# Three-layer gated block on one core: new orders within the steps, stack loads behind the first shift row, three stack loads a batch

### What does this kernel compute?

```python
# x: 32 batches x 256 rows x 256 features; ctx: 32 x 120 x 256; 16 heads of 16
x = x + tanh(g_xattn[0]) * cross_attention(layernorm(x), ctx, ctx, mask0)   # scores clipped
x = x + tanh(g_ffn[0])   * cell(layernorm(x))                               # recurrence over the 32 batches:
#     c = sigmoid(x wf + c uf) * c + sigmoid(x wi + c ui) * tanh(x wc + c uc);  h = tanh(x wo + c_final uo)
x = x + tanh(g_xattn[1]) * group_attention(layernorm(x), ctx, ctx, group_prob, mask1)
x = x + tanh(g_ffn[1])   * (self_attention(xn) + mixture_of_8_experts_top2(xn)),  xn = layernorm(x)
```

### What does the change do?

High parts are stored twice, and the DRAM layout is parity, part, feature, so that a batch's stacks come with three loads in place of eight. In layers two and three the loads also wait until the first half of batch m's shift rows has been moved. On TensorE, ScalarE, VectorE and GpSimd the functions of a step stand in a new order in all three layers. The functions themselves are otherwise the same, and GpSimd's load of the group probabilities waits for a later event. Cut to its core:

```diff
-        q_d = [... [B, 2, BOTH, PAIRS * S] ...]
+        q_d = [... [B, 2, 3, HD, PAIRS * S] ...]
+        IN_Q, IN_K = ((0, 2), (1,)), ((0, 1), (2,))
...
-            def store_parts(L, n, part, hl, ready, dst, N):
+            def store_parts(L, n, part, hl, ready, dst, N, copies):
                 sp.wait_ge(ready.sem, ready.at(L, n))
-                sp.dma_start(dst[n, part].rearrange("(m r) (j t) -> (r j) m t", m=KT, t=N),
-                             hl[:, part, :, 0:N].bitcast(F32)).then_inc(parts_stored.sem, 16)
+                for i in copies[part]:
+                    sp.dma_start(dst[n, :, i].rearrange("m r (j t) -> (r j) m t", t=N),
+                                 hl[:, part, :, 0:N].bitcast(F32)).then_inc(parts_stored.sem, 16)
...
                 sp.wait_ge(scores_made.sem, scores_made.at(L, n - 2))
+                if L > 0 and m is not None:
+                    sp.wait_ge(shift_moved.sem, shift_moved.at(L, m, 16))
                 queries = q_stack[:, slot].rearrange("p j t -> p (j t)").bitcast(F32)
-                sp.dma_start(queries[0:2 * BOTH], q_d[L][n].rearrange("l r n -> (l r) n")).then_inc(stack_loaded.sem, 16)
-                sp.dma_start(queries[2 * BOTH:3 * BOTH], q_d[L][n, 0]).then_inc(stack_loaded.sem, 16)
+                sp.dma_start(queries[0:STACK], q_d[L][n].rearrange("m i r n -> (m i r) n")).then_inc(stack_loaded.sem, 16)
                 for par in range(2):
-                    for i, part in enumerate((0, 0, 1)):
-                        at = BOTH * i + HD * par
-                        sp.dma_start(k_stack[at:at + HD, slot, par, 0:PAIRS * KN[L]].bitcast(F32),
-                                     k_d[L][n, part, HD * par:HD * (par + 1)]).then_inc(stack_loaded.sem, 16)
+                    mine = slice(3 * HD * par, 3 * HD * (par + 1))
+                    sp.dma_start(k_stack[mine, slot, par, 0:PAIRS * KN[L]].bitcast(F32),
+                                 k_d[L][n, par].rearrange("i r n -> (i r) n")).then_inc(stack_loaded.sem, 16)
...
             def load_group(slot, n):
-                pool.wait_ge(probs_g_ready.sem, probs_g_ready.at(1, n - 2))
+                pool.wait_ge(probs_g_ready.sem, probs_g_ready.at(1, n - 1, 1))
```

TensorE's order in a step of layer two, from its middle on (a call stands for the lines with its guard):

```diff
     second(l, 4), second(l, 5), products(l, 2)
+    shift_half(m, 0)
     second(l, 6), second(l, 7)
-    vals(n)
-    shift_half(m, 0)
-    tops(m, 4), products(l, 4), tops(m, 5), products(l, 6), tops(m, 6), tops(m, 7)
+    tops(m, 4), products(l, 4), tops(m, 5), tops(m, 6), products(l, 6), tops(m, 7)
     turn_attended_tile(l, 0)
     second(m, 0)
-    turn_attended_tile(l, 1)
     second(m, 1)
-    second(m, 2)
-    shift_half(m, 1)
+    turn_attended_tile(l, 1)
+    vals(n)
+    shift_half(m, 1)
+    second(m, 2)
     turn_back(l)
```

More of the change, by code:

```diff
@@ L96, in flamingo_block @@
         x3_d = nc.dram_tensor("x3_d", [B, S, D], F32, kind="Internal").ap()
-        BOTH = 2 * HD
-        q_d = [nc.dram_tensor(f"q_d{L}", [B, 2, BOTH, PAIRS * S], F32, kind="Internal").ap() for L in range(3)]
-        k_d = [nc.dram_tensor(f"k_d{L}", [B, 2, BOTH, PAIRS * (S2 if L < 2 else S)], F32, kind="Internal").ap()
+        q_d = [nc.dram_tensor(f"q_d{L}", [B, 2, 3, HD, PAIRS * S], F32, kind="Internal").ap() for L in range(3)]
+        k_d = [nc.dram_tensor(f"k_d{L}", [B, 2, 3, HD, PAIRS * (S2 if L < 2 else S)], F32, kind="Internal").ap()
                for L in range(3)]
+        IN_Q, IN_K = ((0, 2), (1,)), ((0, 1), (2,))
         ident = sb("ident", [P, P])
@@ L456, in cross_body @@
                     for part, ready in ((0, qh_ready), (1, ql_ready)):
-                        store_parts(L, n, part, qhl, ready, q_d[L], S)
+                        store_parts(L, n, part, qhl, ready, q_d[L], S, IN_Q)
                     for part, ready in ((0, kh_ready), (1, kl_ready)):
-                        store_parts(L, n, part, khl, ready, k_d[L], S2)
+                        store_parts(L, n, part, khl, ready, k_d[L], S2, IN_K)
                 if n is not None:
-                    load_stacks(L, 1 - slot, n)
+                    load_stacks(L, 1 - slot, n, m)
                 if l is not None:
@@ L473, in experts_body @@
                     for part, ready in ((0, qh_ready), (1, ql_ready)):
-                        store_parts(L, n, part, qhl, ready, q_d[L], S)
+                        store_parts(L, n, part, qhl, ready, q_d[L], S, IN_Q)
                 if n is not None:
                     for part, ready in ((0, kh_ready), (1, kl_ready)):
-                        store_parts(L, n, part, khl, ready, k_d[L], KN[L])
-                    load_stacks(L, 1 - slot, n)
+                        store_parts(L, n, part, khl, ready, k_d[L], KN[L], IN_K)
+                    load_stacks(L, 1 - slot, n, m)
                 if l is not None:
@@ L642, in first_layer @@
                     load_residual(0, m)
+                if ahead is not None:
+                    load_x(0, ahead)
+                if p is not None:
+                    load_mask(0, p)
             def second_layer(slot, m, n, l, r, p, ahead):
@@ L655, in second_layer @@
                     spread_root(1, p)
+                    load_ctx(1, p)
                 if n is not None:
[L657 to L661, removed]
+                    keys_mask(1, 1 - slot, n)
                 if p is not None:
@@ L665, in second_layer @@
                     load_residual(1, m)
+                if ahead is not None:
+                    load_x(1, ahead)
+                if n is not None:
+                    load_group(1 - slot, n)
             def third_layer(slot, m, n, l, r, p, ahead):
@@ L669, in third_layer @@
                     spread_root(2, p)
+                if m is not None:
+                    first_bias(slot, m)
+                    first_experts(slot, m)
                 if ahead is not None:
@@ L834, in first_layer @@
                 if l is not None:
+                    exponential(0, l, 4)
+                if n is not None:
+                    high(0, n, q_made, qh_ready, qhl, 1, "bq", S)
+                if l is not None:
+                    exponential(0, l, 5)
+                    exponential(0, l, 6)
+                    exponential(0, l, 7)
                     attended_half(0, l, 1)
@@ L927, in third_layer @@
                     expert_rows_turned(slot, n)
+                if l is not None:
+                    attended_half(2, l, 0)
                 if m is not None:
                     expert(slot, m, 0, 0)
-                    expert(slot, m, 0, 1)
                 if n is not None:
-                    high(2, n, k_made, kh_ready, khl, 0, "bk", S)
+                    high(2, n, q_made, qh_ready, qhl, 1, "bq", S)
                 if l is not None:
@@ L938, in third_layer @@
                 if n is not None:
-                    high(2, n, q_made, qh_ready, qhl, 1, "bq", S)
+                    high(2, n, k_made, kh_ready, khl, 0, "bk", S)
                 if l is not None:
@@ L1189, in first_layer @@
                     maximum(0, m, 2)
+                if r is not None:
+                    cell_rows_low(r)
+                if m is not None:
                     maximum(0, m, 3)
@@ L1224, in first_layer @@
                     normalised(0, p)
+                if m is not None:
+                    clip(slot, m, 2)
                 if l is not None:
@@ L1246, in second_layer @@
                     shift_half(1, m, 0)
+                if l is not None:
+                    group(1 - slot, l, 4)
+                    group(1 - slot, l, 5)
                 if n is not None:
@@ L1274, in second_layer @@
                     normalised(1, p)
+                if n is not None:
+                    values(1, 1 - slot, n)
+                if l is not None:
+                    add_bias(1, l)
                 if m is not None:
@@ L1364, in third_layer @@
                     maximum(2, m, 7)
+                if n is not None:
+                    queries_low(2, n)
+                if m is not None:
                     shift_half(2, m, 0)
@@ L1710, in first_layer @@
             def first_layer(slot, m, n, l, r, p):
+                if l is not None:
+                    products(0, 1 - slot, l, 2)
                 if m is not None:
                     tops(0, slot, m, 0, l)
-                    tops(0, slot, m, 1, l)
                 if n is not None:
@@ L1716, in first_layer @@
                 if m is not None:
-                    tops(0, slot, m, 2, l)
-                    tops(0, slot, m, 3, l)
+                    tops(0, slot, m, 1, l)
                 if r is not None:
                     turn_recurrent(r)
+                if m is not None:
+                    tops(0, slot, m, 2, l)
+                if n is not None:
+                    keys(0, n)
+                if m is not None:
+                    tops(0, slot, m, 3, l)
                 if l is not None:
                     second(0, 1 - slot, l, 4, m)
-                    products(0, 1 - slot, l, 2)
+                if n is not None:
```

(65 more changed lines are left out.)

171 lines of the change are left out of this document (65 added, 106 removed).

### What did one profiled run look like?

How to read it: one execution, slowest core, us unless ns; L and a number is a source line. 1 busy time by engine, 2 the same in 40 slices (tenths; PEclk the granted TensorE clock), 3 DMA queues, 4 the chain that set the end, 5 groups by cost and what they waited for, 6 DMA issues and landing times.

```text
span 2765.2 us, 62543 instructions
## 1 busy us (share of the span) xinstructions
PE 2561.9 (93%) x18696; PEld 1981.1 (72%) x18696; DVE 1993.5 (72%) x4792; ACT 1305.0 (47%) x2826; POOL 1047.5 (38%) x1173
## 2 busy tenths in 40 slices
PE   4999999999999578998999897799999999999998
PEld 3788888888887456666666664577777777777775
DVE  6777777777775168877777775577777777777775
ACT  2444444444444134444444342355566565655655
POOL 4345444444543455544454440222222222222221
PEclk7999999999999799999999998899999999999999
DMA  5644545444452176666666562454445544455442
GB/s 147 158 127 119 137 121 130 119 129 128 120 136 60 51 183 185 172 173 159 166 176 162 154 171 56 118 113 100 107 100 121 116 103 107 103 123 114 103 100 59
DMA packets 221900, 347.51 MB, mean 126 GB/s; under 512 B 64680, under 2 KB 182080, under 8 KB 209536
## 3 DMA queue, kind: packets, MB, share of 16 engines
q1 hardware_dynamic: 187408, 255.30, 37.8%
q0 software_dynamic: 28672, 86.28, 11.4%
q10 hardware_dynamic: 5744, 4.98, 0.6%
HBM read 218.51 MB, written 124.78 MB: 124 GB/s over the span
## 4 chain that ended last, share of the span: by engine, by line
PE 84%; DMA 6%; DVE 4%; issue 2%; ACT 2%; POOL 1%; SPq 1%; ACTq 0%; DVEq 0%; POOLq 0%
PE dense L1431 25%; PE score L1431 23%; PE work L1431 17%; PE o_ps L1431 10%; DMA q_stack<-shift_t 4%; PE work L1443 3%; PE work L1579 2%; PE work L1667 2%; ACT shift_t L806 1%; PE dense L1667 1%; DMA k_stack<-k_d 1%; DVE probs L1113 1%; DVE top L1082 1%; ACT att_n L816 1%; PE dense L1443 0%
## 5 line engine op out<-in xcount | busy, mean ns | idle before, releaser
L1082 DVE TENSOR_REDUCE top<-score 128x4 f32<-128x480 f32 (+1 forms) x1024 | 662.0, 671 | 334.3 <-PE score L1431 326.2
L784 ACT ACTIVATE probs<-score 128x512 f32<-128x512 f32 (+1 forms) x768 | 434.2, 596 | 296.0 <-PE score L1431 269.3
L1431 PE MATMUL score<-k_stack,q_stack 96*128 96x240 f32 (+1 forms) x1536 | 491.1, 392 | 8.9 <-DMA k_stack<-k_d 7.1
L1431 PE MATMUL dense<-parts_w,turned_parts 128*128 128x512 f32 (+1 forms) x1920 | 497.7, 379 | 0.0
L1431 PE MATMUL score<-q_stack,k_stack 100*120 100x256 f32 (+1 forms) x2048 | 447.2, 317 | 36.9 <-DMA q_stack<-shift_t 32.9
L1431 PEld LDWEIGHTS score<-q_stack,k_stack 100*120 100x120 f32 (+1 forms) x2048 | 322.9, 188 | 144.0 <-issue 51.2
L1431 PEld LDWEIGHTS score<-k_stack,q_stack 96*128 96x128 f32 x1536 | 301.9, 197 | 78.6 <-DVE top L1082 38.0
L1431 PEld LDWEIGHTS dense<-parts_w,turned_parts 128*128 128x128 f32 x1920 | 315.3, 190 | 35.6 <-issue 0.4
L1431 PE MATMUL dense<-turned_parts,parts_w 128*128 128x256 f32 x2304 | 312.3, 288 | 6.0 <-POOL turned_parts L541 6.0
L623 POOL TENSOR_TENSOR rstd<-var_eps,neg_half 128x2 f32<-128x2 f32 x96 | 83.1, 866 | 560.0 <-DVE var_eps L1045 560.0
L1431 PEld LDWEIGHTS dense<-turned_parts,parts_w 128*128 128x128 f32 x2304 | 289.6, 192 | 7.7 <-POOL turned_parts L541 6.9
(11 more groups left out here) (154 smaller groups left out, 4387.1 us busy)
## 6 DMA issues: line engine op xcount, KB each, us to landing
q_d<-qhl SPq DMA_DIRECT2D x192, 256.0 KB, 2.2
q_stack<-q_d SPq DMA_DIRECT2D x96, 512.0 KB, 4.7
q_stack<-q_d SPq DMA_DIRECT2D x96, 256.0 KB, 5.5
k_stack<-k_d SPq DMA_DIRECT2D x192, 128.0 KB, 7.3
k_stack<-k_d SPq DMA_DIRECT2D x384, 60.0 KB, 5.1
x_d<-y SPq DMA_DIRECT2D x64, 256.0 KB, 3.0
x_in<-x_d POOLq DMA_DIRECT2D x64, 256.0 KB, 3.8
x_res<-x_d POOLq DMA_DIRECT2D x64, 256.0 KB, 3.3
```

The lines of the kernel that those rows point to most:

```text
L784: act.activation(at, score[0:KQ[L], u % 2, :], ACT.Exp, scale=SCALE).then_inc(probs_ready.sem, 1)
L1082: dve.tensor_reduce(top[:, t, heads * j:heads * (j + 1)], score[:, u % 2, 0:heads * keys].rearrange("p (h k) -> p h k", h=heads), AX.X, AL ...
L1431: return pe.matmul(dst, lhs, rhs, start=start, stop=stop, skip_group_check=True)
```

### How fast was the old version?

| | |
|---|---|
| time, median of 3 runs | 2762.27 us |
| the profiled execution, time / span | 2766.71 / 2765.2 us |
| PE (TensorE matmul) busy | 2561.9 us, 93% of the span |
| VectorE / ScalarE / GpSimd busy | 72% / 47% / 38% |
| data moved by DMA | 347.51 MB in 221900 packets |
| chain that ended last | PE 84%, DMA 6% (of it the move of the shift rows 4%), VectorE 4% |

### What happened to the run time?

Run time went down by 2.7%.

The kernel after the change takes 2692.29 us (median of 4 runs, 2691.52 to 2694.02); the kernel before takes 2765.16 us beside it. The ratio is 0.9734, with a 95% interval of 0.9705 to 0.9763: about 73 us faster. The profiled execution has a span of 2691.0 us.

What follows compares the result with a forecast made beforehand. The prediction took the matrix engine to bound layers one and three, and layer two to have 67 us idle. Waits of 45.4 us there, about 50 over 32 batches, 35 kept: 2762 less 35 is 2727 us, range 2692 to 2768.

Steps and rivals of the forecast that it cites:

- layer one could not gain: Layer one: matrix engine busy 808.63 of 820 us, so a new order has only a few microseconds of idle time to remove.
- The forecast of 35 us: Layer two: gain kept out of about 50 us, because waits for VectorE's maxima will end part of the time set free.
- 50 us of waits: Layer two: waits for the shift-row move and the transposition copy both go, 45.4 us times 32 batches over 29 steps.
- the earlier first shift transposition: Layer two: first shift transposition put ahead of two more score units, to help remove the waits; no size of its own.
- 24.49 us: Layer two: step length, from small moves ending at 1305.07 and 1329.56 on the chain; 710 us hold 29 steps.
- 0.95 us a step for the move: Layer two: score products wait for the transfer moving shift rows into the query stack, 27.6 us in all, 24 times.
- 0.6 us for the copy of the transposition: Layer two, per step: products after the second shift transposition wait for ScalarE to copy it out, 17.8 us in all.
- The wait for the maxima: Layer two: waits for VectorE's maxima, 36.3 us on the same engine, will end part of the time set free.
- taken as unchanged: Layer three: matrix engine busy 898.22 of 900 us, so no new order gains more than a few microseconds.
- slower end: Layers one and three: products before inputs are ready, half a microsecond over 64 steps, plus late layer-two loads: about 2795 us; slower 0.17.
- the 41 MB more of data: DMA: second copies of the high parts, 40 MB on 347 MB, at a DMA share of 0.62 that leaves room.

### Why the time fell by 73 us and not by 35

**The main cause, in layer one (33 us) and layer two (32 us), is the new orders of work within the steps.** With the new orders alone, and the stores, loads and waits left as before, the kernel took 2703 us, with layer one at 793.6 us in place of 823.6 and layer two at 626.6 in place of 658.6. The double stores with three loads, alone, took 2763 us, about half a per cent less than the kernel before beside it. Some 5 of layer one's 33 us may belong to the one execution that was profiled: two runs with layer one's order as before took 818 us there.

**The step that failed is that layer one could not gain.** The prediction read 808.63 busy of 820 us as an engine with no idle time to remove, and put layer one's gain at zero. It was 32.9 us, almost all of what was missing. Over 20 steps the busy time itself fell from 532.66 to 513.41 us with the same products at the same granted clock: it had held waits. The idle time before the weight loads had them, 45.9 us before and 24.8 us after; the difference, 21.1 us, is the time saved in these steps. The Trainium skill bears on this in "Perfetto Trace Analysis", section "Identifying the Most-Contended Engine": matmul busy share is no good measure of how near the engine is to its limit, and the busy share of weight loads is one to use instead. The trace agrees: in those 20 steps that share was 460.20 of 536.82 us, 86%, where matmuls showed 99%.

The largest of these waits is known: 16.8 us for VectorE's maxima, none after. VectorE's maximum of a score unit takes 0.67 us, a unit on TensorE about 0.4 us, and the kernel has two PSUM banks for scores; so units behind each other wait, and units with a turn or the keys between them do not. With layer one's first four units put together in the changed kernel and nothing else altered, it took 2730 us, layer one was back at 823.6 us and a step at 26.95 us in place of 25.80: 0.64 us of that in waits for the maxima and most of the rest where the keys then stood close behind the turn that feeds them.

**Layer two: part of the mechanism right, the size by luck.** The forecast of 35 us, kept by judgement out of 50 us of waits, met 31.6 us; how, the next paragraph says. That the move of the first shift row suffered from the stack loads is shown: one line added to the kernel before, the wait of the loads behind the move, gave 2739 us and layer two 635.3 us, with no wait for the move left. But in the change that line is idle in layer two: without it the kernel took 2697 us, and layer two 626.7 us. In the new orders the first load comes 2.7 us behind the move where it was 0.48 us ahead, because the move is issued 1.8 us earlier in the step and the loads 1.4 us later. That this is how the orders cure layer two rests on the traces: in the kernel before and in the one with the double stores alone, a product waited for the move in every step in which the first load was issued ahead of it, in four of the five in which it came at most 0.23 us behind, and in none in which it came later. With the new orders the loads came ahead in a single step of one run, 0.36 us, and there the wait came back, 0.5 us; a whole kernel of that kind was not had. The further 8.7 us between 635.3 and 626.6 us are two steps, of 27.6 and 24.3 us, that the one line left long; the other 27 took 21.61 us, as after the change. The first of the two waits 4.8 us for a maximum, 1.3 us with the new orders; what makes the second long is open. With the double stores in place the earlier first shift transposition, which the prediction also counted, was no gain: put back, layer two took 619.9 us, 7 us less.

**A wait was taken for the time that it costs.** The prediction read 24.49 us, the distance of two moves on the chain, as the length of every step, and counted 0.95 us a step for the move and 0.6 us for the copy of the transposition. The 24.49 us went from the move of a long step (25.8 us) to that of the next; the 29 steps were 22.71 us in the mean, and 23 of them 21.8. In those 23 steps the waits for the move were 16.1 us in all, and with the one line added, which leaves no such wait, the ordinary steps were only 0.2 us shorter (21.6 us). The loss lay in the six others, which hold 26.9 of the 31.6 us: four with a pause of the weight loads of 2.2 to 2.8 us, one with waits of 1.2 us and less, and one that waited 4.79 us for a maximum, all six at a granted clock of 0.81 to 0.93. The cost of the lowered clock was no term of the sum. Of the wait for the copy no gain is seen: with the one line alone it is 17.8 us as before, after the change 3.9 us, and the ordinary steps are equally long, with other waits in its place. The wait for the maxima, which was to take part of the gain back, did not: it fell from 36.3 to 10.5 us, and to 16.7 us with the one line alone, since much of it was the wait for the move seen on the weight loads.

**Layer three** was taken as unchanged and gained 8.9 us. The new orders bring none of that: alone they took 912.4 us there, in place of 911.2. With the double stores and three loads besides it was 907.5 to 907.7 us in three runs, and with the wait of the loads behind the move as well 901.8 to 902.4 us; in the two pairs that differ in that line alone it is worth 5.4 and 5.8 us. So most of the 11 us between the new orders alone (2703 us) and the whole change lie here. By which waits was not traced.

**No slower end came.** The new orders shortened layer one and left layer three within about 1 us, and the 41 MB more of data did not show: a step of layer one is 26.82 us with the double stores alone and 26.84 us before.

### What carries over to other kernels?

A TensorE that shows 99% busy can still gain 4% from a new order: add up the idle time before its weight loads, by what ended it, over a whole number of steps, and put other ready work between products that wait in turn for another engine's evacuation. Read step lengths from a repeated store over many steps before multiplying a wait by their number: a mean can be a few bad steps. A small transfer that a product waits for belongs ahead of the large loads beside it, and an earlier issue of the one, a later issue of the others, or a wait on one line can bring that about. Do not count every wait in a table as time to be had: 16 us of waits for the move in ordinary steps were worth about 5 us.

### What did the hardware show that was not expected?

A pause of TensorE can cost more than its length, and need not. In layer two before, the weight loads waited 2.81 us up to 1532.35 us, and from 1532 to 1540 us the granted clock was 0.50, the lower level of 1.2 GHz; the step took 27.45 us, where the one after it, without such a wait, took 21.70. After the change the granted clock was 1.00 over the 29 steps (0.97 before). The Trainium skill's page "TensorE: Matmul & The Clock Gate", section "HAM oscillation — how this bites in real kernels", tells of longer waits for transfers that bring the engine back to the lower clock; the trace agrees in kind: four steps with waits of 2.2 to 2.8 us had a granted clock of 0.81 to 0.93. But the length of the wait alone does not tell. A fifth step, of 24.31 us at 0.93, had no wait over 1.2 us, and with the double stores alone two steps stand near each other of which one has a wait of 2.81 us and the lower clock, the other a wait of 3.01 us and the full one (columns as above):

```profile
1542.33:1569.87 27.54, 24.24 (x162) 17.58 (x161) 18.39 (x41) 9.49 (x20) 10.83 (x13) 0.81 0.58 163
...
1594.41:1618.34 23.93, 20.20 (x162) 14.43 (x161) 17.38 (x41) 9.49 (x20) 10.84 (x13) 1.00 0.59 164
```

The wait at full clock made the step 2.5 us longer than the next (21.46 us), the one at the lower clock 6.1 us. What decides between them is not shown.
